# Up products of a small mixture of experts: two fp32r parts against plain 32-bit on two 64-row bands

## The edit

The up products take the 32-bit values directly: a weight block of 64 rows x 128 is used in two bands of rows, one for each token group, and a unit's four products (two v, two bands) have 256 columns each. A unit's pair of banks now holds one token group in each bank, v = 0 in the lower half and v = 1 in the upper, and the semaphore for ScalarE comes once, after all four. The fp32r parts of weights, activations and router go; the activations are turned once. Which pair of banks a unit uses is a table: three pairs for units 0 to 11, four from the thirteenth on, and four gate buffers. The second turn stands before unit 5 (before: 6). The shift of the logits moves from GpSimd to VectorE, and three buffers get memory of their own. `layouts` makes the router's weights block-diagonal.

```diff
@@ -43,7 +43,7 @@
 PER_REST = P // REST
 RESTS = -(-NE // PER_REST)
 CH = RESTS + NE
-UPBUF = 3
+GATES = 4
...
@@ -253,17 +250,22 @@
             return vo3[HALF * h2:HALF * h2 + HALF, p, 4 * g:4 * g + 4, :, h2, 0:FHD]
 
         SCORE_BANKS = (6, 2)
-        TURNED_BANKS = ((1, 4), (3, 7))
-        UP_BANKS = ((2, 6), (1, 3), (0, 5))
-        DOWN_BANKS = (4, 3, 0, 5, 4, 3, 0, 5)
-        REST_SPREAD_BANKS = (0, 5, 2, 6, 1, 3)
+        TURNED_BANKS = ((1, 3), (4, 4))
+        UNIT_BANK = (5, 2, 0) * 4 + (4, 6, 2, 0, 4, 6, 2, 0, 4, 2)
+        DOWN_BANKS = (6, 1, 4, 5, 6, 1, 4, 5)
+        REST_SPREAD_BANKS = (4, 5, 2, 3, 0, 1)
         LOGITS_BANK = 4
         ROUTED_BANK = 7
-        SPREAD_BANKS = (7, 1, 7, 1, 2, 6, 1, 6)
-        FINAL_BANKS = (2, 6)
-        REST_BANKS = (4, 7)
-        HIGH_AFTER = 3
-        PARTS_AT = 6
+        SPREAD_BANKS = (7, 0, 7, 0, 2, 3, 0, 3)
+
+        def up_result(n, v):
+
+            return PS[:, UNIT_BANK[n]:UNIT_BANK[n] + 2, v * HC:(v + 1) * HC]
+
+        FINAL_BANKS = (2, 3)
+        REST_BANKS = (6, 7)
+        RESIDUAL_AT = 3
+        TURN_AT = 5
         ROUTE_AT = 7
         ROUTE_TURN = 2 * CH - 1
         CENTRED_BANKS = (6, 7)
...
@@ -646,12 +648,11 @@
                            start=False, stop=True, skip_group_check=True)
                 t.then_inc(sem("fo_mm"), 1)
 
-            def parts_to_features(g):
-                pe.wait_ge(sem("parts_ready"), g + 1)
-                for s in range(2):
-                    for u in (2 * g, 2 * g + 1):
-                        t = tp(PS[:, TURNED_BANKS[s][g], (u % 2) * P:(u % 2 + 1) * P], parts[:, 2 * u + s].rearrange("q l d -> q (l d)"), ident)
-                t.then_inc(sem("parts_turned"), 1)
+            def normed_to_features(g):
+                pe.wait_ge(sem("rms2_normed"), g + 1)
+                for u in (2 * g, 2 * g + 1):
+                    t = tp(PS[:, TURNED_BANKS[g][u % 2], (u % 2) * P:(u % 2 + 1) * P], h5n[:, u * P:(u + 1) * P], ident)
+                t.then_inc(sem("h5_turned"), 1)
 
...
@@ -670,52 +671,56 @@
             open3(1)
             mix3(3)
             stay_awake(2, 1)
-            parts_to_features(0)
+            normed_to_features(0)
             mixed_to_features("att3", 7, 1)
 
             def router_products():
 
-                pe.wait_ge(sem("router_made"), 3)
-                for t8 in range(8):
-                    u, s = t8 // 2, t8 % 2
-                    t = mm(PS[:, LOGITS_BANK, t8 * 2 * NE:(t8 + 1) * 2 * NE], xf[:, u // 2, s, (u % 2) * P:(u % 2 + 1) * P],
-                           router_parts[:, :, :].rearrange("q l e -> q (l e)"), start=True, stop=True)
+                pe.wait_ge(sem("router_made"), 1)
+                for u in range(4):
+                    t = mm(PS[:, LOGITS_BANK, u * 2 * NE:(u + 1) * 2 * NE], xf[:, u * P:(u + 1) * P], router_s[:, :],
+                           start=True, stop=True)
                 t.then_inc(sem("logits_mm"), 1)
 
             def routes_to_rows():
                 pe.wait_ge(sem("route_split"), 1)
+                pe.wait_ge(sem("hh_ready"), freed_at[ROUTED_BANK])
                 for u in range(4):
                     t = tp(PS[:, ROUTED_BANK, u * P:(u + 1) * P], route_parts[:, u].rearrange("q c l k -> q (c l k)"), ident)
                 t.then_inc(sem("routes_turned"), 1)
 
-            def half_ready(g):
-                pe.wait_ge(sem("xf_ready0"), g + 1)
-                pe.wait_ge(sem("xf_ready1"), g + 1)
-
-            pe.wait_ge(sem("up_split"), 3)
-            half_ready(0)
+            pe.wait_ge(sem("up_scaled"), 3)
+            pe.wait_ge(sem("xf_by_vector"), 1)
+            pe.wait_ge(sem("xf_by_scalar"), 1)
+            freed_at = {}
             for n in range(2 * CH):
                 g, ch = n // CH, n % CH
                 if n == 1:
                     output3(1)
                 if n == 2:
                     pe.wait_ge(sem("h45_ready"), 1)
-                if n == PARTS_AT:
+                if n == TURN_AT:
                     pe.wait_ge(sem("h45_ready"), 2)
-                    parts_to_features(1)
+                    normed_to_features(1)
                 if n == ROUTE_AT:
-                    half_ready(1)
+                    pe.wait_ge(sem("xf_by_scalar"), 2)
                     router_products()
                 if n == ROUTE_TURN:
                     routes_to_rows()
-                if n >= UPBUF:
-                    pe.wait_ge(sem("hh_ready"), n - UPBUF + 1)
-                moving = xf[:, g].rearrange("q s c -> q (s c)")
+                banks = (UNIT_BANK[n], UNIT_BANK[n] + 1)
+                if max(freed_at.get(bank, 0) for bank in banks) > 0:
+                    pe.wait_ge(sem("hh_ready"), max(freed_at.get(bank, 0) for bank in banks))
+                if LOGITS_BANK in banks:
+                    pe.wait_ge(sem("logits_read"), 1)
+                for bank in banks:
+                    freed_at[bank] = n + 1
                 for v in range(2):
                     at = (2 * ch + v) * P
-                    up = PS[:, UP_BANKS[n % UPBUF][v], :]
-                    mm(up, up_hi[:, at:at + P], moving, start=True, stop=False)
-                    mm(up, up_lo[:, at:at + P], moving, start=False, stop=True).then_inc(sem("up_mm"), 1)
+                    for s in range(2):
+                        r = slice(HALF * s, HALF * s + HALF)
+                        t = mm(PS[:, UNIT_BANK[n] + s, v * HC:(v + 1) * HC], up_w[r, at:at + P], xf[r, g * HC:(g + 1) * HC],
+                               start=True, stop=True)
+                t.then_inc(sem("up_mm"), 1)
...
@@ -870,11 +875,6 @@
                 act.wait_ge(sem("att1_back"), g + 1)
                 f(half(attended, g), PS[:, BACK1_BANKS[g], 0:HC], ACT.Copy).then_inc(sem("att1_ready"), 1)
 
-            def up_high(n):
-                piece = slice(UP_PIECES[n], UP_PIECES[n + 1])
-                act.wait_ge(sem("up_scaled"), n + 1)
-                f(up_hi[:, piece], up_w[:, piece], ACT.Copy).then_inc(sem("up_high"), 1)
-
...
@@ -888,12 +888,8 @@
                     last_slot1(1)
                 if w == 2:
                     values1(1)
-                if w in (3, 4):
-                    up_high(w - 3)
                 if w == W8 - 3:
                     attended_copy1(0)
-                if w == W8 - 2:
-                    up_high(2)
...
-            def high_part(g):
-
-                act.wait_ge(sem("rms2_normed"), g + 1)
-                f(parts[:, 4 * g:4 * g + 4, 0, :].bitcast(F32R), tiles(h5n)[:, 4 * g:4 * g + 4], ACT.Copy)\
-                    .then_inc(sem("high_ready"), 1)
-
             def turned_copy(g):
-                act.wait_ge(sem("parts_turned"), g + 1)
-                f(xf[:, g, 1, :], PS[:, TURNED_BANKS[1][g], 0:HC], ACT.Copy).then_inc(sem("xf_ready1"), 1)
+
+                act.wait_ge(sem("h5_turned"), g + 1)
+                start = 0 if g else P
+                f(xf[:, g * HC + start:(g + 1) * HC], PS[:, TURNED_BANKS[g][1], start:HC], ACT.Copy).then_inc(sem("xf_by_scalar"), 1)
 
...
@@ -991,15 +983,13 @@
             attended_copy3(1)
 
             for n in range(2 * CH):
-                act.wait_ge(sem("up_mm"), 2 * n + 1)
-                if n >= UPBUF:
-                    act.wait_ge(sem("hh_ready"), n - UPBUF + 1)
-                f(gate[:, n % UPBUF, :], PS[:, UP_BANKS[n % UPBUF][0], :], ACT.Silu).then_inc(sem("gated"), 1)
+                act.wait_ge(sem("up_mm"), n + 1)
+                if n >= GATES:
+                    act.wait_ge(sem("hh_ready"), n - GATES + 1)
+                f(gate[:, n % GATES, :].rearrange("q (s c) -> q s c", s=2), up_result(n, 0), ACT.Silu).then_inc(sem("gated"), 1)
                 if n == 0:
                     squares3(1)
-                if n == HIGH_AFTER:
-                    high_part(1)
-                if n == PARTS_AT - 1:
+                if n == TURN_AT:
                     turned_copy(1)
...
@@ -1112,13 +1097,6 @@
             pool.wait_ge(sem("down_summed"), 7)
             g_.tensor_tensor(blocks, blocks, down_sums[:, :, 1:2].to_broadcast([P, CH, D]), ALU.subtract).then_inc(sem("down_centred"), 1)
 
-            pool.wait_ge(sem("v2_centred"), 2)
-            for n in range(3):
-                piece = slice(UP_PIECES[n], UP_PIECES[n + 1])
-                pool.wait_ge(sem("up_scaled"), n + 1)
-                pool.wait_ge(sem("up_high"), n + 1)
-                g_.tensor_tensor(up_lo[:, piece], up_w[:, piece], up_hi[:, piece].bitcast(F32), ALU.subtract).then_inc(sem("up_split"), 1)
-
...
@@ -1422,15 +1398,9 @@
                 v.tensor_tensor(tiles(h5n)[:, ts], PS[:, 4 * g, 0:HC].rearrange("q (t d) -> q t d", d=D),
                                 rstd_rms[:, ts].unsqueeze(2).to_broadcast([P, 4, D]), ALU.mult).then_inc(sem("rms2_normed"), 1)
 
-            def low_part(g):
-                ts = slice(4 * g, 4 * g + 4)
-                ve.wait_ge(sem("high_ready"), g + 1)
```

(65 more changed lines are left out.)

## The program it belongs to

```python
flat = _rmsnorm(x, ln2_w).reshape(-1, Cx)              # 1024 tokens x 64
probs = softmax(flat @ router_w.T, axis=-1)            # 8 experts
tp, ti = top_k(probs, 2)
tp = tp / (sum(tp) + 1e-09)
weights = sum(tp[..., None] * one_hot(ti, 8), axis=1)
...
# per expert e, HID = 170:
#   (silu(flat @ w1[e].T) * (flat @ w3[e].T)) @ w2[e].T, weighted by weights[:, e]
# then x + the experts' sum, and a final layer norm
```

## Where the time went without the edit

| | us |
|---|---|
| median of 3 runs (115.19 to 116.15) | 115.31 |
| span of the profiled execution | 113.6 |
| TensorE busy (824 matmul records) | 100.9 (89%) |
| VectorE busy | 77.6 (68%) |
| ScalarE busy | 66.9 (59%) |
| GpSimd busy | 47.7 (42%) |
| first up product to last (L717, L718) | 72.5 to 95.5 |
| VectorE busy from 80 to 90 us | 8.27 of 10 |

### Its profile

The page is one execution under the profiler, slowest core; times in us unless marked ns, Lnnn a source line. Parts: engine busy times, 40 slices in busy tenths (PEclk is TensorE's granted clock), DMA queues, the critical chain, the costliest instruction groups (busy, mean ns, idle before and its releaser), DMA issues.

```text
span 113.6 us, 2205 instructions
## 1 busy us (share of the span) xinstructions
PE 100.9 (89%) x824; PEld 64.7 (57%) x827; DVE 77.6 (68%) x169; ACT 66.9 (59%) x128; POOL 47.7 (42%) x75
## 2 busy tenths in 40 slices
PE   5998987999999999988879888899999999999810
PEld 2344546466767746464559665687888775324400
DVE  0001526597988445595679974589589999999981
ACT  5003653986686954946488558467476667577140
POOL 7500016899998499004352073030012350827300
PEclk9999999999999999999999999999999999999996
DMA  3999994000000000000000000000000000000004
GB/s 107 382 378 419 434 417 189 0 0 0 0 6 0 3 0 3 6 0 0 0 3 6 0 0 6 0 0 0 0 0 6 0 0 0 0 3 0 0 0 92
DMA packets 2826, 6.99 MB, mean 61 GB/s; under 512 B 1280, under 2 KB 1408, under 8 KB 2688
## 3 DMA queue, kind: packets, MB, share of 16 engines
q1 hardware_dynamic: 2272, 6.72, 15.3%
q10 hardware_dynamic: 544, 0.13, 0.5%
HBM read 6.59 MB, written 0.26 MB: 60 GB/s over the span
## 4 chain that ended last, share of the span: by engine, by line
PE 73%; DVE 11%; ACT 9%; issue 3%; POOL 1%; ACTq 0%; DVEq 0%; POOLq 0%
PE PS L717 9%; PE PS L718 9%; PE PS L725 7%; PE PS L399 5%; PE PS L332 4%; PE PS L410 4%; PE PS L366 4%; PE PS L314 4%; PE PS L584 3%; PE PS L356 3%; PE PS L424 3%; PE PS L733 2%; ACT shared_f L818 2%; DVE shifted L1276 1%; PE PS L381 1%
## 5 line engine op out<-in xcount | busy, mean ns | idle before, releaser
L717 PE MATMUL PS<-xf,up_hi 128*128 128x512 f32 x44 | 17.8, 405 | 0.2 <-DVE xf L1433 0.2
L718 PE MATMUL PS<-xf,up_lo 128*128 128x512 f32 x44 | 17.3, 394 | 0.0
L1485 DVE TENSOR_TENSOR shared_h<-PS,shared_f 128x512 f32<-128x512 f32 x22 | 15.0, 683 | 3.4 <-ACT shared_f L997 3.1
L997 ACT ACTIVATE shared_f<-PS 128x512 f32<-128x512 f32 x22 | 13.1, 596 | 6.4 <-PE PS L718 6.3
L804 ACT ACT_TABLE_LOAD x9 | 11.5, 1283 | 0.9 <-PEq L1702 0.7
L1274 DVE TENSOR_REDUCE top<-PS 128x8 f32<-128x512 f32 x12 | 8.3, 688 | 2.2 <-PE PS L399 1.9
L717 PEld LDWEIGHTS PS<-xf,up_hi 128*128 128x128 f32 x44 | 8.3, 188 | 2.2 <-issue 0.4
L718 PEld LDWEIGHTS PS<-xf,up_lo 128*128 128x128 f32 x44 | 8.3, 188 | 1.8
L1276 DVE TENSOR_TENSOR shifted<-PS,top 128x512 f32<-128x512 f32 x12 | 8.3, 691 | 0.4
L1095 POOL TENSOR_SCALAR up_w<-up_w,pack_a_sb 128x896 f32<-128x896 f32 (+1 forms) x3 | 8.0, 2671 | 0.0
L725 PE MATMUL PS<-shared_h,down_w 128*64 128x512 f32 x32 | 7.8, 605 | 0.0
(11 more groups left out here) (208 smaller groups left out, 214.2 us busy)
## 6 DMA issues: line engine op xcount, KB each, us to landing
shared_x<-x_dram SPq DMA_DIRECT2D x3, 512.0 KB, 7.1
up_w<-pack_d_dram SPq DMA_DIRECT2D x1, 1408.0 KB, 11.3
shared_x<-x_dram SPq DMA_DIRECT2D x2, 576.0 KB, 4.1
pack_c_sb<-pack_c_dram SPq DMA_DIRECT2D x1, 796.5 KB, 12.8
shared_x<-x_last_dram SPq DMA_DIRECT2D x2, 288.0 KB, 5.5
pack_b_sb<-pack_b_dram SPq DMA_DIRECT2D x1, 455.0 KB, 8.5
down_w<-pack_e_dram SPq DMA_DIRECT2D x1, 352.0 KB, 13.0
pack_a_sb<-pack_a_dram SPq DMA_DIRECT2D x1, 162.0 KB, 5.5
```

Source lines behind the costliest of these rows:

```text
L717: mm(up, up_hi[:, at:at + P], moving, start=True, stop=False)
L718: mm(up, up_lo[:, at:at + P], moving, start=False, stop=True).then_inc(sem("up_mm"), 1)
L997: f(gate[:, n % UPBUF, :], PS[:, UP_BANKS[n % UPBUF][0], :], ACT.Silu).then_inc(sem("gated"), 1)
L1485: v.tensor_tensor(hh[:, ch, :, g * HC:(g + 1) * HC], PS[:, UP_BANKS[n % UPBUF][1], :].rearrange("q (s c) -> q s c", s=2), gate[:, n % UPBU ...
```

## Forecast, written ahead of the run

The prediction took TensorE to set the end from 72.5 to 95.5 us. Its terms, -0.9 + 1.0 + 0.3 - 0.2 + 0.3, gave +0.5 us, so 115.8 us, range 114.0 to 117.4.

## On the chip

Change in run time: +2.0%.

The changed kernel took 117.52 us (median of 4 runs, 117.17 to 118.20) against 115.25 us (4 runs) for the kernel before: ratio 1.0198, 95% interval 1.0149 to 1.0248. It is slower, by 1.5 to 2.5%. The profiled execution's span is 115.9 us against 113.6, so the two traces show the difference, 2.3 us (2.22 us with the spans to a hundredth, 113.64 and 115.86).

A forecast was written before the change was run, and what follows sets the result against it.

The forecast's parts named there:

- +1.4 us in its middle: Middle of the up stage: +1.0 us stall at the turn, +0.3 router copy, -0.2 transposes, +0.3 ScalarE's wait.
- Ahead of the stage, the high and low parts and half the transposes go: -0.9 us.: Before the up stage: only the normalised piece is left, at about 0.41 us, two of four transposes go, copies halve; 0.9 us gained.
- TensorE stalls about 1.2 us at the turn: Second turn before unit five: about 2.1 us to the residual, one unit (0.93 us) to do; stall 1.2 us against 0.2 before.
- 0.3 us for the copy, -0.2 us for two transposes fewer.: Middle of the up stage: about 0.3 us more for the copy before the router; two transposes fewer return 0.2 us.
- ScalarE waits for a whole unit, 0.3 us under the router's steps.: Up stage under the router's steps: ScalarE waits for a whole unit, costing about 0.3 us with three buffers.
- TensorE is the limit throughout, and a unit keeps 0.93 us.: Up stage, 72.5 to 95.5 us: TensorE sets the end; no gain from 22 units, perhaps 0.03 us a unit lost.
- the 0.16 us that I took off: Up units: tail by which a 0.40 us record outlasts its 0.23 us slot, taken off 1.09 us to leave about 0.93.
- the fourth pair gives nothing back: Up stage: the fourth pair gains nothing while TensorE is the limit.
- The fp32r preparations lie off the chain: nothing.: fp32r preparations on ScalarE and GpSimd: off the chain of waits, so removing them changes nothing.
- Nothing behind the up stage.: After the up stage: the forecast's sum has no term for it.

## Looking back

### Why the prediction was wrong

The forecast was 115.8 us (114.0 to 117.4), from -0.9 us ahead of the up stage and +1.4 us in its middle, with nothing elsewhere. The kernel took 117.52 us against 115.25, 2.3 us more.

The main cause of the slower time is the place of the second turn, the transposes of the second half of the activations. It went from before unit 6 to before unit 5 of the up stage. TensorE then waits 0.96 us for VectorE's residual, the unit behind the turn comes late, and with it ScalarE's copy, which holds the router's products up by another 0.18 us. They start 8.86 us behind the first up product instead of 7.48. From there a chain of small router steps, tied to the units on VectorE, runs for about 14 us to the transposes of its result (13.97 us before, 13.86 to 14.20 in seven kernels of the new form). With three pairs of banks and buffers instead of four the last 14 units took 0.85 us longer and the chain did not, so the delay goes to the end in full. With the turn put back before unit 6, the copy in its place and the products unchanged, the router's products started 7.82 us behind the first up product, 1.04 us earlier, and the kernel took 116.21 us; with GpSimd's scaling of the up weights also moved out of the first attention it took 115.11 us, 0.9986 of the kernel before (0.9964 to 1.0008).

The prediction had counted that delay. What it lacked stood outside the two places that it summed: these gave -1.01 and +1.61 us, +0.6 where it had +0.5, and the other 1.6 to 1.7 us lie in the first attention (+0.59), behind the up stage (about +0.8) and in the start of the embedding's copy (+0.25). The steps that failed are the two that it put at nothing, the removed fp32r preparations and all that follows the stage. Step by step:

- *Ahead of the stage, the high and low parts and half the transposes go: -0.9 us.* Right: from the last exponential of the first attention to the first up product 33.72 us against 34.73, -1.01.
- *TensorE stalls about 1.2 us at the turn, since from the end of unit three it takes 2.1 us to the residual and TensorE has one unit to do.* Near in size (0.96 us), by luck. The terms add up to 2.24, not 2.1 us. And the path starts a unit earlier: from the end of unit two (76.08) run Silu, product, normalisation, the next product and the residual, which let the turn start at 78.75, 2.67 us later, while TensorE had two units to do.
- *0.3 us for the copy, -0.2 us for two transposes fewer.* The copy cost 0.18 us. The transposes gave nothing back: the next up products start 0.36 us behind the turn's first transpose in both kernels (78.64 and 79.00, 78.75 and 79.11).
- *ScalarE waits for a whole unit, 0.3 us under the router's steps.* These became 0.23 us longer, but not for that reason. GpSimd started one step 0.49 us behind VectorE's end instead of 0.14; in the three kernels in which it did not, the router's steps took 13.86 us, less than before the change.
- *TensorE is the limit throughout, and a unit keeps 0.93 us.* Wrong twice. A unit takes 0.87 us: 8 records added 1.06 us to the chain and 16 added 1.95, so the tail of this form is about 0.2 us, and the 0.16 us that I took off came from the fp32r records. Each of the three breaks in the up products ahead of the router's products costs at least that tail, 0.7 us together where they cost 0.2, and so the new form is slower there, 7.82 us against 7.48 with the turn in its old place, though its units are faster. And the gain of the later units is not cashed, since the router's chain is the limit: with three pairs of banks and buffers instead of four, the last 14 units before the transposes took 13.24 instead of 12.39 us, and the stretch from the first up product to the end stayed at 43.5 us. The forecast did say that the fourth pair gives nothing back, but with TensorE as the reason; the reason is the router.
- *The fp32r preparations lie off the chain: nothing.* This step failed. Off the chain they were, but GpSimd's other work moved when they went. Its scaling began 0.56 us earlier, VectorE's three key-slot operations at 27 us took 2.14 us instead of 0.88, and the first attention became 0.59 us longer. With the scaling moved to 39 us they took 0.88 us, and the kernel 116.63 us. How often the two meet is open: of the five profiled kernels of the new form with the scaling in its place, one had 0.88 us without any edit to GpSimd, and the one with the two operations put back had 2.29 us. The kernel before also had executions of 116.3 to 116.7 us, of which there is no trace.
- *Nothing behind the up stage.* This step failed too: it was left out of the sum, and it holds about +0.8 us from the router's transposes to the end: 0.23 us to the next products, 0.42 us until the last `hh` starts, 0.1 to 0.2 us from there to the end. All seven kernels of the new form have 20.4 to 20.5 us from these transposes to the end, against 19.7 before.

The 0.42 us come from the single signal of a unit. The last Silu waits for all four products where it waited for half of them. VectorE's timeline of the kernel before,

```profile
95.73 0.69 DVE L1485 TENSOR_TENSOR shared_h<-PS,shared_f 128x512 f32<-128x512 f32 x1
96.34 2.48 DVE L1553 TENSOR_TENSOR shared_h<-PS,shared_h 126x512 f32<-126x512 f32 x4
```

and of the changed kernel,

```profile
97.82 0.69 DVE L1444 TENSOR_TENSOR shared_h<-PS,shared_f 128x512 f32<-128x512 f32 x1 [0.42 <-ACT shared_f L989]
98.42 2.47 DVE L1509 TENSOR_TENSOR shared_h<-PS,shared_h 126x512 f32<-126x512 f32 x4
```

show the new gap of 0.42 us ahead of the last unit; from the weighting that follows it (96.34 and 98.42) the first of the final sums stands 10.3 us off in both, so VectorE carries the lateness on. This cause was read from the traces and not run by itself.

Three parts of the 2.3 us are no doing of the new products or of the order of work as far as the traces show: the embedding's copy starts between 8.59 and 9.34 us over the eight traces (+0.25 us here), GpSimd's late start of one router step costs 0.35 us, and 0.1 to 0.2 us lie behind VectorE's last normalisation, where the results are stored.

The range missed because the sum held only the stage that the diff works in and the steps just ahead of it. It gave faster 0.25 and within 1% 0.45, and left 0.30 for slower, which came about.

### What to carry to other kernels

When products are made faster in a stage that also carries a chain of small dependent steps on other engines, measure that chain from its first input to its first reader: if it sets the end of the stage, the products' speed behind its start is worth nothing, and what counts is when the chain starts. Place the operation that starts it by the wait that it meets, and its copy by the engine that is free at that moment. And after taking work off GpSimd, look at what VectorE does at the time to which the rest of GpSimd's work has moved; it is part of the change even where no line of it is in the diff.

### What the runs showed of the hardware

- Plain 32-bit products of 64 rows x 128 weights and 256 columns on two row bands overlap: the records come in pairs that start 0.007 us apart, a pair every 0.216 us, so eight records of 382 ns each went by in 0.87 us at full granted clock (1.00, the 2.4 GHz level). This is what the Trainium skill, "TensorE: Matmul & The Clock Gate", Part 3 on packing small matmuls, says of products in different row groups, and the trace agrees. Four fp32r products of 512 columns over 128 rows, with the same result, took 0.93 us.
- Three VectorE tensor-scalar operations of 128 x 256 with both sides in SBUF took 0.88 us together with GpSimd idle or, in two traces, inside one GpSimd tensor-scalar operation, and 1.75, 1.76, 2.14 and 2.29 us in four others with GpSimd's scaling under way. In these traces it goes with where GpSimd's next piece begins. In all four slow cases the operation under way at that moment ended 0.15 us behind the end of the old piece (27.90 against 27.75 us in the changed kernel), and the operation after it took 1.09 us. Operations whose usual end lay 0.78 us or more ahead of the piece's end kept their 0.35 us; those whose usual end would have lain 0.52 us ahead of it or less were held. The three operations started 3.82 us behind the scaling in both fast cases and 4.31, 4.63, 5.01 and 5.02 us behind it in the slow ones. The Trainium skill, "SBUF — State Buffer", section "SBUF: two separate sides", has a port pair that the two engines lock against each other for a whole instruction. The operations held to the end of a piece fit it; those of 0.35 us in the middle of a GpSimd operation, and those of 1.09 us that ended in the middle of one, do not fit a lock held for the whole of it, so when the two engines block each other stays open here.
- The router's steps from its products to its transposes took 13.86 us in three of the kernels and 14.18 to 14.20 in four; the difference is one GpSimd step that starts 0.47 to 0.49 us behind the VectorE operation it reads from, instead of 0.14 to 0.15. It came in the four kernels with the same GpSimd instructions and in none of the others; its cause stays open.
